# A fused MetaFormer layer: the position network's bias moved from TensorE to DVE, x's first norms moved ahead, one weight split moved later

## What was changed

Three things are changed. First, in `rel_mlp` the matmuls of bias by R are gone. R is made on all 128 partitions; DVE adds bias times R to each half bank and writes it to SBUF (`pre`), for block m + 1 ahead of the lo part of block m; ScalarE makes the hi part and the square from `pre`, and the separate ReLU in full is gone, as DVE's lo part now contains the maximum with zero. TensorE starts a layer with the first three quarters of k for two blocks and comes to the last quarter after them. Second, the statistics, roots and norms of the first two tiles of x are made at the end of `rel_mlp` and not at the start of `values`. Third, in the first group the two halves of w2 are split at steps 4 and 6, not at 2 and 4, and they are loaded ahead of y's third block, of x and of y's fourth block, not after them.

```diff
-        bias = sb("mlp_bias", [1, L - 1, E])
+        bias = sb("mlp_bias", [P, (L - 1) * EC])
...
-        relu_sq = sb("mlp_relu_sq", [P, 2, 2, W_REL])
-        relu, sq = relu_sq[:, 0], relu_sq[:, 1]
+        pre_sq = sb("mlp_pre_sq", [P, 2, 2, W_REL])
+        pre, sq = pre_sq[:, 0], pre_sq[:, 1]
         T = sb("mlp_T", [P, W_REL])
-        R = sb("mlp_R", [1, W_REL])
+        R = sb("mlp_R", [P, W_REL])
...
-                if i < L - 1:
-                    sp.dma_start(bias[:, i, :], d[f"L0_conv_rpe_b{i + 1}"].unsqueeze(0)).then_inc(bias_loaded, 16)
+                if i == 0:
+                    sp.dma_start(bias[:], d["rpe_b"]).then_inc(bias_loaded, 16)
...
+            def bank_free(use):
+                if use < EC:
+                    pe.wait_ge(lo_ready, use + 1)
+                    pe.wait_ge(squared, use + 1)
+                else:
+                    pe.wait_ge(pre_ready, 2 * (use - EC + 1))
+            def products(l, m, n, weights, ks):
+                c = slice(m * P, (m + 1) * P)
+                for k in ks:
+                    if m == 0 and n == 0:
+                        pe.wait_ge(lo_ready, EC * (l - 1) + k + 1)
+                    mm = three(banks[2 * ((EC * l + m) % 3) + n][:, 0:HW], [t[:, k, c] for t in weights],
+                               [half(t[:, k, :], n) for t in H[(l - 1) % 2]], k == 0, k == EC - 1)
+                return mm
+            def sum_squares(l, done):
+                pe.wait_ge(added, EC * l)
+                for i in range(2):
+                    if l > 1:
+                        pe.wait_ge(rooted, 2 * (l - 2) + i + 1)
+                    nc.tensor.matmul(banks[6 + i][:, 0:HW], ones[:], half(T, i), start=True, stop=True).then_inc(done, 1)
             pe.wait_ge(pos_loaded, 48)
-            for l in range(L):
...
+            for m in range(EC):
+                if m >= 3:
+                    bank_free(m - 3)
+                for n in range(2):
+                    nc.tensor.matmul(banks[2 * (m % 3) + n][:, 0:HW], pos_w[:, m * P:(m + 1) * P], half(pos, n),
+                                     start=True, stop=True).then_inc(prod, 1)
+            pe.wait_ge(ones_set, 1)
+            for l in range(1, L + 1):
+                weights, made, done = (w[(l - 1) % 2], prod, summed) if l < L else (wout, a_prod, col_summed)
+                pe.wait_ge(w_lo, l if l < L else len(pieces))
+                for m in range(2):
+                    bank_free(EC * l + m - 3)
...
-                            nc.tensor.matmul(out[n], pos_w[:, c], half(pos, n), start=True, stop=True).then_inc(prod, 1)
-                            continue
-                        for k in range(EC):
-                            if m == 0 and n == 0:
-                                pe.wait_ge(lo_ready, EC * (l - 1) + k + 1)
-                            three(out[n], [t[:, k, c] for t in w[(l - 1) % 2]], [half(t[:, k, :], n) for t in H[(l - 1) % 2]],
-                                  k == 0, False)
...
-                                nc.tensor.matmul(banks[6 + i][0:1, 0:HW], ones[:, 0:1], half(T, i),
-                                                 start=True, stop=True).then_inc(summed, 1)
-                    if l:
-                        if m == 0:
-                            pe.wait_ge(bias_loaded, 16 * (L - 1))
-                            pe.wait_ge(rooted, 2 * l)
-                        for n in range(2):
-                            nc.tensor.matmul(out[n], bias[:, l - 1, c], half(R, n), start=False, stop=True).then_inc(prod, 1)
...
                     for n in range(2):
...
+                        products(l, m, n, weights, range(EC - 1))
+                for m in range(2):
+                    for n in range(2):
+                        products(l, m, n, weights, range(EC - 1, EC)).then_inc(made, 1)
+                    if m == 0:
+                        sum_squares(l, done)
+                for m in range(2, EC if l < L else DC):
+                    if m == 2 or l < L:
+                        bank_free(EC * l + m - 3)
+                    for n in range(2):
+                        if l == L and m >= 3:
+                            pe.wait_ge(a_scaled, 2 * (m - 3) + n + 1)
+                        products(l, m, n, weights, range(EC)).then_inc(made, 1)
...
-                        nc.scalar.activation(half(R, n), banks[6 + n][0:1, 0:HW], ACT.Sqrt, scale=1.0 / E).then_inc(rooted, 1)
+                        nc.scalar.activation(half(R, n), banks[6 + n][:, 0:HW], ACT.Sqrt, scale=1.0 / E).then_inc(rooted, 1)
                 for m in range(EC):
                     use = EC * l + m
-                    if use >= 2:
-                        act.wait_ge(lo_ready, use - 1)
-                    act.wait_ge(prod, 2 * use + 2)
                     bank = [banks[2 * (use % 3) + n][:, 0:HW] for n in range(2)]
-                    for dst in (relu[:, use % 2], H[l % 2][0][:, m]):
-                        for n in range(2):
-                            ins = nc.scalar.activation(half(dst, n), bank[n], ACT.Relu)
-                        ins.then_inc(relu_ready, 1)
+                    if l == 0:
+                        act.wait_ge(prod, 2 * use + 2)
+                    else:
+                        act.wait_ge(pre_ready, 2 * (use - EC + 1))
+                    for n in range(2):
+                        ins = nc.scalar.activation(half(H[l % 2][0][:, m], n), half(pre[:, use % 2], n) if l else bank[n], ACT.Relu)
+                    ins.then_inc(hi_ready, 1)
                     if use >= 2:
                         act.wait_ge(added, use - 1)
                     for n in range(2):
-                        ins = nc.scalar.activation(half(sq[:, use % 2], n), bank[n], ACT.Square)
+                        ins = nc.scalar.activation(half(sq[:, use % 2], n), half(pre[:, use % 2], n) if l else bank[n], ACT.Square)
                     ins.then_inc(squared, 1)
...
+            nc.gpsimd.memset(env.minus_half[:], -0.5).then_inc(half_set, 1)
+            pool.wait_ge(half_set, 1)
+            for s in range(2):
+                inverse_root(nc, pool, env, s, s)
...
+            def add_bias(l, m):
+                use = EC * l + m
+                if m == 0:
+                    dve.wait_ge(bias_loaded, 16)
+                    dve.wait_ge(rooted, 2 * l)
+                if use >= EC + 2:
+                    dve.wait_ge(hi_ready, use - 1)
+                    dve.wait_ge(squared, use - 1)
+                    dve.wait_ge(lo_ready, use - 1)
+                for n in range(2):
+                    dve.wait_ge(prod, 2 * use + n + 1)
+                    nc.vector.scalar_tensor_tensor(out=half(pre[:, use % 2], n), in0=half(R, n), scalar=bias[:, EC * (l - 1) + m:EC * (l - 1) + m + 1],
+                                                   in1=banks[2 * (use % 3) + n][:, 0:HW], op0=ALU.mult, op1=ALU.add).then_inc(pre_ready, 1)
+            def low(l, m):
+                use = EC * l + m
+                if l:
+                    dve.wait_ge(pre_ready, 2 * (use - EC + 1))
+                dve.wait_ge(hi_ready, use + 1)
+                if l == 0:
+                    dve.wait_ge(squared, use + 1)
+                for n in range(2):
+                    src = half(pre[:, use % 2], n) if l else banks[2 * (use % 3) + n][:, 0:HW]
+                    ins = nc.vector.scalar_tensor_tensor(out=half(H[l % 2][1][:, m, :], n), in0=src, scalar=0.0,
+                                                         in1=half(H[l % 2][0][:, m, :], n).bitcast(F32), op0=ALU.max, op1=ALU.subtract)
+                ins.then_inc(lo_ready, 1)
+            def add_square(l, m):
+                use = EC * l + m
+                dve.wait_ge(squared, use + 1)
+                if m == 0 and l:
+                    dve.wait_ge(summed, 2 * l)
+                elif m:
+                    dve.wait_ge(added, use)
+                nc.vector.scalar_tensor_tensor(out=T[:], in0=T[:], scalar=RMS_EPS if m == 0 else 1.0,
+                                               in1=sq[:, use % 2], op0=ALU.mult, op1=ALU.add).then_inc(added, 1)
             for l in range(L):
+                if l:
+                    add_bias(l, 0)
                 for m in range(EC):
-                    use = EC * l + m
-                    dve.wait_ge(relu_ready, 2 * (use + 1))
-                    nc.vector.tensor_tensor(H[l % 2][1][:, m, :], relu[:, use % 2], H[l % 2][0][:, m, :].bitcast(F32),
-                                            ALU.subtract).then_inc(lo_ready, 1)
-                    dve.wait_ge(squared, use + 1)
-                    if m == 0 and l:
-                        dve.wait_ge(summed, 2 * l)
-                    elif m:
-                        dve.wait_ge(added, use)
-                    nc.vector.scalar_tensor_tensor(out=T[:], in0=T[:], scalar=RMS_EPS if m == 0 else 1.0,
-                                                   in1=sq[:, use % 2], op0=ALU.mult, op1=ALU.add).then_inc(added, 1)
+                    if l and m + 1 < EC:
```

(112 more changed lines are left out.)

## The computation

```python
# x: (64, 14, 14, 512), all float32
r = pos @ rpe_pos_w + rpe_pos_b                       # 27 x 27 relative positions, 512 wide
for w, b in ((w1, b1), (w2, b2), (w3, b3)):           # "the network"
    r = relu(simple_rms_norm(r)) @ w + b
a = (relu(simple_rms_norm(r)) @ rpe_out_w + rpe_out_b) * 0.999 ** dist    # 1024 wide
n = ln_c(x)
u, v = silu(n @ Wu + bu), silu(n @ Wv + bv)           # 512 -> 1024
y = toeplitz_conv_2d(v, a)                            # per channel and image
x = x + (u * y) @ Wo + bo
t = ln_t(x)                                           # tokens (12544, 512), then Haar steps
ll = interp(haar_ll(t))
h = gelu(ll @ fc1_w.T + fc1_b, approximate=False)
x = x + haar_inverse(h @ fc2_w.T + fc2_b, lh, hl, hh of t)
```

## Baseline

| | |
|---|---|
| median of three runs | 2904.65 us (2903.71 to 2908.26) |
| the profiled execution | 2914.75 us, its span 2912.9 us |
| TensorE matmuls | busy 2794.7 us, 96% of the span |
| DVE | 1938.5 us, 67% |
| ScalarE (ACT) | 998.4 us, 34% |
| GpSimd (POOL) | 365.3 us, 13% |
| granted TensorE clock, mean | 0.981 |

### Profiler output for the unedited kernel

How to read it: one execution, slowest core, us unless ns; L and a number is a source line. 1 busy time by engine, 2 the same in 40 slices (tenths; PEclk the granted TensorE clock), 3 DMA queues, 4 the chain that set the end, 5 groups by cost and what they waited for, 6 DMA issues and landing times.

```text
span 2912.9 us, 50316 instructions
## 1 busy us (share of the span) xinstructions
PE 2794.7 (96%) x17050; PEld 2403.5 (83%) x17050; DVE 1938.5 (67%) x3794; ACT 998.4 (34%) x1901; POOL 365.3 (13%) x307
## 2 busy tenths in 40 slices
PE   8999999999879889799999999999999999999998
PEld 6767877877678878788888888888888888888888
DVE  4456556555578878666766777766666667667775
ACT  5223333333223223333333333333333333333334
POOL 2021001011200000211111111111111111111110
PEclk9999999999989999899999999999999999999999
DMA  3356676676799999722232222232222222332220
GB/s 137 119 171 169 174 213 164 175 195 187 170 257 319 287 291 313 239 69 66 84 93 80 76 72 72 74 91 79 72 72 72 72 72 74 92 89 75 73 59 30
DMA packets 327561, 385.23 MB, mean 132 GB/s; under 512 B 89201, under 2 KB 239473, under 8 KB 321982
## 3 DMA queue, kind: packets, MB, share of 16 engines
q1 hardware_dynamic: 202798, 274.95, 31.1%
q10 hardware_dynamic: 124656, 108.91, 14.4%
HBM read 221.20 MB, written 162.53 MB: 132 GB/s over the span
## 4 chain that ended last, share of the span: by engine, by line
PE 55%; DVE 1%; issue 1%; SPq 0%; DMA 0%; ACT 0%; POOL 0%; DVEq 0%; POOLq 0%
PE work L1071 28%; PE acc L1071 18%; PE ffn L1071 10%; PE ffn L1096 0%; SPq L983 0%; DVE zh L1303 0%; DVE u L1300 0%; DVE zl L1305 0%; DMA x<-in_fc_wT 0%; DVE s L1250 0%; DVE r L1246 0%; DVE xtl L1233 0%; ACT w_hi L1169 0%; ACT u L1188 0%; SPq L973 0%
## 5 line engine op out<-in xcount | busy, mean ns | idle before, releaser
L1188 ACT ACTIVATE u<-work,bu 128x512 f32<-128x512 f32 (+1 forms) x200 | 135.9, 680 | 785.5 <-PE work L1071 785.5
L704 DVE STREAM_TRANSPOSE T<-xt 128x672 f32<-128x672 f32 x448 | 344.8, 841 | 78.1 <-PE psB L825 61.1
L1348 DVE TENSOR_TENSOR hl<-hf,hh 128x256 fp32r<-128x256 f32 (+1 forms) x400 | 168.7, 422 | 309.0 <-ACT hh L1208 308.3
L1071 PE MATMUL acc<-wo_hi,zh 128*128 128x512 f32 x784 | 310.6, 396 | 10.4 <-DVE zl L1305 10.3
L1071 PE MATMUL work<-xth,wu_hi 128*128 128x512 f32 (+1 forms) x800 | 315.9, 395 | 4.7 <-DVE xtl L1233 4.7
L597 PE MATMUL psVA<-wv_hi,xthA 128*128 128x512 f32 x784 | 320.1, 408 | 0.0
L1071 PE MATMUL work<-xth,wu_lo 128*128 128x512 f32 (+1 forms) x800 | 313.8, 392 | 0.0
L1071 PE MATMUL work<-xtl,wu_hi 128*128 128x512 f32 (+1 forms) x800 | 313.7, 392 | 0.0
L597 PE MATMUL psVA<-wv_lo,xthA 128*128 128x512 f32 x784 | 311.9, 398 | 0.0
L597 PE MATMUL psVA<-wv_hi,xtlA 128*128 128x512 f32 x784 | 311.5, 397 | 0.0
L1071 PE MATMUL acc<-wo_lo,zh 128*128 128x512 f32 x784 | 309.9, 395 | 0.0
(11 more groups left out here) (133 smaller groups left out, 5558.6 us busy)
## 6 DMA issues: line engine op xcount, KB each, us to landing
y_scratch<-yB ACTq DMA_DIRECT2D x128, 392.0 KB, 8.9
xA<-in_x SPq DMA_DIRECT2D x98, 256.0 KB, 3.4
xt_scratch<-xtA SPq DMA_DIRECT2D x98, 256.0 KB, 3.5
xt<-xt_scratch SPq DMA_DIRECT2D x24, 1024.0 KB, 7.6
x<-in_x SPq DMA_DIRECT2D x24, 1024.0 KB, 5.1
out<-r SPq DMA_DIRECT2D x23, 1024.0 KB, 5.2
y<-y_scratch SPq DMA_DIRECT2D x232, 98.0 KB, 2.5
xt<-rel_kernel SPq DMA_DIRECT2D x256, 74.5 KB, 8.3
```

Of the source, the lines that this page charges most:

```text
L704: tr = nc.vector.transpose(turned[:, :, jj], windows)
L1071: mm = nc.tensor.matmul(out, a[p], b[q], start=(first and i == 0), stop=(last and i == 2))
L1188: nc.scalar.activation(u[:, m % 2, 0:n], work[m % 2][:, 0:n], ACT.Silu, bias=bu[:, m:m + 1]).then_inc(u_ready, 1)
L1348: nc.vector.tensor_tensor(hl[:, m % HR, 0:pairs], hf[:, m % 2, 0:pairs], hh[:, m % HR, 0:pairs].bitcast(F32), ALU.subtract).then_inc(hl_re ...
```

## On the chip

Change in run time: -0.58%.

| | before | after |
|---|---|---|
| median | 2904.07 us (5 runs, 2901.87 to 2908.26) | 2885.89 us (5 runs, 2878.65 to 2889.91) |
| ratio | | 0.9942, 95% interval 0.9922 to 0.9962 |
| profiled execution | 2914.75 us, span 2912.9 us | 2878.65 us, span 2876.8 us |

The kernel became 18.2 us faster by the medians, 0.6%. The forecast was 27.5 us, so the gain is two thirds of the one summed up. The median lies inside the range given, 2868 to 2887 us, close to its upper end. The ratio in the table is an estimate of its own and not the quotient of the two medians, which is 0.9937; by 0.9942 the gain is 16.8 us, and 0.9942 of the 2904.65 us known at the forecast is 2887.8 us, just above the range.

A forecast was written before the change was run, and what follows sets the result against it. TensorE was taken to bound the kernel wherever the change acts, with early savings reaching the end almost whole. The terms 17.0 + 1.5 + 3 + 6 = 27.5 us gave 2877 us, range 2868 to 2887 us.

The forecast's parts named there:

- The bias matmuls: Network: twelve blocks with a bias each lose four bias matmuls, 1.42 us a block, saving 17.0 us.
- a shorter wait: Network: of TensorE's 4.6 us wait for lo parts, 1.5 us goes, as two blocks' first three quarters cover the chain.
- its case against: Network: DVE's three passes make 6.9 us a block, replacing 5.63 us; 15 us lost, about 2911 us; unlikely, slower 0.03.
- 2.29 us a pass: Network: time one DVE pass of 732 columns took while GpSimd was splitting, assumed for bias, lo and square sum.
- The price of 1.42 us a block: Network: time from the start of a block's four bias matmuls to the next ordinary product, in a 5.63 us period.
- The first norms of x: Start of values: TensorE's 3.9 us wait for the first normed tile moves into idle DVE time, saving 3 us.
- The later split of w2: Last stage, first group: TensorE's 9.4 us wait for z shrinks as w2 is there when split; 6 us net saved.
- some 4 us: Last stage, first group: new waiting expected because w2 now goes ahead of y's third block.

## Looking back

### Why the gain came out a third smaller than forecast

The main cause of the measured outcome: taking the bias off TensorE makes the network shorter, but nearly half of that is given back, most of it in its third layer, where GpSimd splits two pieces of weights back to back (in a split it makes the lo part, which is what rounding to the hi part leaves over). Each split holds a DVE half pass for the activations' lo part until it has ended, TensorE waits 5.8 us, and its granted clock falls to 0.51. With the weights' lo parts made by DVE and not by GpSimd, and nothing else changed, the network ended at 112.6 us and not at 122.3 us; before the change it ended at 132.9 us. The whole kernel then took 2877.04 us against 2885.89 us, a difference that the intervals of the runs don't separate.

- **The bias matmuls, forecast 17.0 us, and a shorter wait, forecast 1.5 us: measured 10.6 us together.** This is the step that failed. What the forecast left at nothing was the loss through DVE. It named the mechanism as its case against (DVE passes that grow while GpSimd splits weights), priced it at 2.29 us a pass, and put it away because GpSimd splits only beside some of the blocks. A lo part was held in two of the twelve blocks. In the second layer its two halves took 3.06 us and not 0.98 us, and TensorE was waiting for that same split in any case; in the third they took 4.17 and 4.84 us, and TensorE waited for them. A mean over the blocks was the wrong measure: two splits in a row lie on the chain to the next layer, and one such place costs what many small ones would not.
- **2.29 us was not the price of a pass.** The kernel before shows it already, in two splits and the passes beside them (start us, us):

```profile
36.48 4.57 POOL L313 TENSOR_TENSOR mlp_wlo<-v_chunk,mlp_whi 128x2048 fp32r<-128x2048 f32 x1 [19.56 <-ACT mlp_whi L293]
39.54 2.29 DVE L324 TENSOR_TENSOR mlp_hlo<-mlp_relu_sq,mlp_hhi 128x732 fp32r<-128x732 f32 x1 [3.87 <-ACT mlp_hhi L281]
61.91 5.00 POOL L313 TENSOR_TENSOR wv_lo<-v_chunk,wv_hi 128x2048 fp32r<-128x2048 f32 x1 [1.06 <-ACT wv_hi L293]
64.99 2.71 DVE L324 TENSOR_TENSOR mlp_hlo<-mlp_relu_sq,mlp_hhi 128x732 fp32r<-128x732 f32 x1 [2.52 <-ACT mlp_hhi L281]
```

Four passes for lo parts took 3.84, 2.29, 2.29 and 2.71 us there, and each ended 0.8 us behind a split's end; an undisturbed one takes 0.92 us. So a held pass lasts as long as the split has still to run, and then about its own time. TensorE's waits for lo parts in that kernel (0.98, 0.98 and 2.67 us) all stood behind undisturbed passes, so the holding cost nothing visible before the change.
- **What the rest of the step was worth.** With no split on GpSimd beside the biased layers the network was 20.3 us shorter than before (132.9 to 112.6), near the 18.5 us forecast, but in part by luck. The count, 48 matmuls in twelve blocks, was right. The price of 1.42 us a block was a little small: without the bias a block's 24 product matmuls take 4.03 us (45.24 to 49.27 us in that kernel) where the period was 5.63 us, so 1.60 us a block and 19.2 us for all. The 1.5 us of shorter waiting did not come: TensorE's waits for the activations' lo parts fell from 4.6 to 1.9 us, but two for the weights' lo parts (1.8 us) and one for the scaled products (1.8 us) were new, and all its waits up to the network's end are 12.2 us before and 12.4 us in that kernel.
- **What the place in the third layer cost.** From the second to the third root of the mean square, which ScalarE takes once a layer, it took 25.5 us before, 28.15 us after and 19.7 us with the weights' lo parts on DVE. So in this layer the changed kernel was slower than the old one, although four blocks' bias matmuls were gone. Of the 8.5 us between 28.15 and 19.7, TensorE's waits for the activations' lo parts are 5.8 us against 0.65 us, so 5.2 us; the remaining 3.3 us go with the clock, granted at 0.51 from 60 to 70 us against 1.00. The other 1.2 of the 9.7 us lie ahead of the second root, where TensorE waited 2.8 us for GpSimd's split itself and DVE's was ready sooner.
- **Why DVE is held.** In the kernel after, the first lo half began at 52.65 us and lasted until 56.83 us, the split beside it ended at 56.42 us; the second half began at 56.74 us and lasted until 61.58 us, the next split ended at 61.19 us. Each ended 0.4 us behind a split's end; an undisturbed half takes 0.53 us. A bias pass that reads its product from PSUM took 0.59 us in the middle of a split (33.36 us, the split from 32.98 to 37.86 us). The Trainium skill, SBUF — State Buffer, section "Who interferes with whom", states that a DVE instruction with two SBUF inputs contends with a GpSimd instruction that reads SBUF. The traces agree: the lo pass has two inputs in SBUF, the bias pass has one there and one in PSUM. The same page, section "Summary: rules for kernel authors", says that the later one "fully blocks" until the first is done; the 4.17 and 4.84 us agree.
- **Was it the new order on DVE?** No. With each bias taken right before its own lo part, not a block ahead, the network ended at 128.7 us, 6.4 us later, and the kernel took 2891.05 us. With the same order but the GpSimd splits set apart, the layer in question took 21.1 us and not 28.15 us. So it took 28.15 and 29.0 us in the two profiles where two splits follow each other there, 21.1 us with them set apart and 19.7 us with none. With the splits apart the whole kernel did not gain, though (2884.70 us): the network ended at 121.7 us, as one split came to disturb the next layer and the clock fell elsewhere in that execution.
- **The first norms of x, forecast 3 us: measured 3.7 us**, from the start of the interpolation to the first projection, 29.2 to 25.5 us; four profiles with this part have 25.5 to 25.6 us. Right in reason, and near in size.
- **The later split of w2, forecast 6 us: measured 4.6 us** in the profile of the full change, and 3.2 us in the profile with this part alone. The reason was right, both ways: TensorE's wait of 9.4 us became one of 5.4 us, now for y's third block behind w2 (forecast some 4 us), and a second of 1.9 to 2.1 us at the first split. The size was a little high: the last stage took 1702.0 to 1704.6 us in the five profiles with this part and 1707.5 us before, so 2.9 to 5.5 us.
- **The sum.** 10.6 + 3.7 + 4.6 = 18.9 us by the stages' starts, 18.2 us by the medians, 27.5 us forecast. Of the 8.6 us missing by stages, 7.9 us are the network's. The rest of the shorter profiled span (36.1 us) is no gain of the change: the convolution, untouched, took 418.3 us in one profile and 400.5 us in the other.

What stays open: which waits bring the clock down. Behind the same wait of 2.8 us at the start of the third layer, the full change's execution kept 1.00 and that with the splits set apart had 0.90 and then 0.76 (as had that with each bias right before its own lo part, behind 4.7 us). The code up to the second root is the same in the first two of these kernels, and from the first root to the second they took 20.4 and 23.2 us. So about 3 us of the network can vary from execution to execution, and the differences between single networks above hold only to that.

### What to carry to other kernels

When work moves from TensorE to DVE, list what GpSimd does at that time and where the moved passes have both tensor inputs in SBUF: in these traces such a pass, started beside a 4.6 us GpSimd split, lasted until that had ended, and two splits back to back held two. Don't take the length of one held pass as its price. Price it at the block that the next layer waits for, not as a mean over all. If DVE has room, giving it the GpSimd work too (2.29 us a piece and not 4.6 us) may be cheaper than sharing, as it was here by 9.7 us in the traces of the network.

### What the runs showed of the hardware that was not expected

- The network was shorter with more work on DVE: four more instructions of 2.3 us each on DVE, and TensorE's waits from 0 to 150 us for the activations' lo parts fell from 6.4 to 1.9 us.
- The granted clock fell to 0.51 from 60 to 70 us, where TensorE had waited 4.38 us up to 61.64 us and then 1.46 us up to 64.38 us, that is to the lower of its two levels, 1.2 GHz, for nearly all of it. The Trainium skill, TensorE: Matmul & The Clock Gate, section "What's actually happening", says that the clock is held at half unless the array is kept busy; the trace agrees.
- The unchanged convolution stage took 400.5, 401.5, 403.2, 404.0, 412.1 and 418.3 us in six profiles. Differences of a few us in a whole kernel had to be read from the stages' starts.
